# Four moves in the order of an attention layer: row sums, a third score slot, and maxima by twos

## The diff under test

The running sum's ones-product of pair 0's first half moves from the values that follow unit 9 to after those of unit 10, with its copy by ScalarE; the rounding of pair 2's bias for the maxima is issued in unit 9 in place of unit 10. The ones-product of each second half (pairs 0 to 3) is issued ahead of the values of unit 15 in place of behind them. In pair 5, the last, scores take three places in turn, the third of them the two first banks of `lot`. The eight maxima of pair 1 that are made in the values' stage use two banks a head pair (`maximum`, one reduction over both heads) at four points, two at each, in place of one bank a head (`head_maximum`) at eight points; counts of semaphores and the banks of the sums follow from that, and one rounding of pair 0's bias is issued one value tile earlier.

```diff
-V_AHEAD = [104 + 5 * n for n in range(IN_V)]
+V_AHEAD = [84, 106, 116, 126]
...
 def slot_at_unit(f, ug):
 
+    u = ug - units_before(0, LAST)
+    if f == 0 and u >= 0:
+        return u % 3
     return (ug + f) % 2
+
+
+def unit_ahead_in_slot(ug):
+
+    return ug - (3 if units_before(0, LAST) + 2 < ug < units_before(1, 0) else 2)
...
+    def score_at(slot):
+
+        return lot[:, 0:2, :] if slot == 2 else score[:, slot, :, :]
...
         if p == LAST:
-            return 0
-        return (2 * maxima_until(p + 1, 1) + 2) % 3 if h else 2
+            return 0 if h else 2
+        if p == LAST - 1 and h:
+            return 2
+        if h or p == 0:
+            return (2 * ((maxima_until(p + 1, 1) if h else maxima_until(p, 10)) - IN_V) + 2) % 3
+        return 2
...
-                if n == VN[0] - 7:
+                if n == VN[0] - 8:
                     bias_hi(0)
...
-                    if ahead and u == (9 if p else 10):
+                    if ahead and u == 9:
                         bias_first(0, p + 2)
...
-                    if u == (10 if p == LAST else 9):
+                    if u == 9 and 0 < p < LAST:
                         sums_copy(0, p, 0)
                     if u == SHIFT_AT and p < LAST:
                         bias_hi(p + 1)
+                    if u == 10 and p in (0, LAST):
+                        sums_copy(0, p, 0)
...
-                for n in range(IN_V):
-                    if V_AHEAD[n] == at:
-                        if n == 2:
-                            bias_lo(0)
-                        head_maximum(n)
+                if at == V_AHEAD[1]:
+                    bias_lo(0)
+                if at in V_AHEAD:
+                    for k in range(2):
+                        maximum(0, 1, 2 * V_AHEAD.index(at) + k)
...
                 elif ug >= 2:
-                    pe.wait_ge(prob_ok, ug - 1)
+                    if (f, p, u) == (0, LAST, 2):
+                        banks_free()
+                        maxima_read()
+                    else:
+                        pe.wait_ge(prob_ok, unit_ahead_in_slot(ug) + 1)
...
-                banks_free(int(u in (2, 10)))
+                banks_free(int(u in (2, 10) or (p, u) == (0, 11)))
...
-                    for e in range(IN_V):
-                        if V_AHEAD[e] == n * CT + i:
-                            head_maximum(e)
+                    if n * CT + i in V_AHEAD:
+                        for k in range(2):
+                            maximum(0, 1, 2 * V_AHEAD.index(n * CT + i) + k)
...
                             if e == SHIFT_AT - 3 and p < LAST:
-                                sums(0, p, 0)
+                                if p:
+                                    sums(0, p, 0)
                                 shift(0, p + 1)
                             values(0, p, e)
                     elif u == 1 and p:
                         for e in range(2 * QT - GROUPED, 2 * QT):
+                            if e == 2 * QT - 1 and p < LAST:
+                                sums(0, p - 1, 1)
                             values(0, p - 1, e)
-                        if p < LAST:
-                            sums(0, p - 1, 1)
                     elif p == LAST and u in (2, 10):
                         sums(0, p - (u == 2), int(u == 2))
+                    elif p == 0 and u == 10:
+                        sums(0, 0, 0)
```

More of the change, by code:

```diff
@@ L251, in max_no @@
 def max_no(f, p, k):
-    return f * 2 * QT + p * OWN_QT + k + 1
+    return f * (2 * QT + IN_V) + p * (OWN_QT if f else 2 * QT) + k + 1
 def max_of_layer_1(p):
-    return 2 * QT + (p + 1) * OWN_QT
+    return 2 * QT + IN_V + (p + 1) * OWN_QT
 PIECES = (8, 4, 4)
@@ L955, in exponential @@
                         act.wait_ge(sum_mm, part_no(0, LAST, e // QT))
-                nc.scalar.activation(prob_at(ug, keys, b - a), score[0:keys, slot_at_unit(f, ug), :, 0:b - a],
+                nc.scalar.activation(prob_at(ug, keys, b - a), score_at(slot_at_unit(f, ug))[0:keys, :, 0:b - a],
                                      ACT.Exp, scale=SCALE).then_inc(prob_ok, 1)
@@ L1169, in maximum @@
                 dve.wait_ge(max_mm, max_no(f, p, k))
+                if f == 0 and p and k == 0:
+                    dve.wait_ge(col_ok, p)
                 banks = mx if k % 2 == 0 else head_out
@@ L1172, in maximum @@
                 nc.vector.reduce_max(dst, banks[:, :, 0:b - a], AX.X).then_inc(max_ok, 1)
-                if f == 0 and k == UNITS[0] - 1:
+                if f == 0 and p == 0 and k == UNITS[0] - 1:
                     dve.wait_ge(max_ok, 2 * QT)
@@ L1181, in head_maximum @@
                 for h in range(2):
-                    dve.wait_ge(half_mm, 2 * n + h + 1)
-                    nc.vector.reduce_max(max_part[:, t, part, h:h + 1], lot[:, (2 * n + h) % 3, :], AX.X)\
+                    dve.wait_ge(half_mm, 2 * (n - IN_V) + h + 1)
+                    nc.vector.reduce_max(max_part[:, t, part, h:h + 1], lot[:, (2 * (n - IN_V) + h) % 3, :], AX.X)\
                         .then_inc(half_max_ok, 1)
                 if k == 2 * QT - 1:
-                    dve.wait_ge(half_max_ok, 2 * (n + 1))
+                    dve.wait_ge(max_ok, 2 * QT + IN_V)
+                    dve.wait_ge(half_max_ok, 2 * (n + 1 - IN_V))
                     columns(p)
@@ L1559, in head_pass @@
                 p, k = n // (2 * QT) + 1, n % (2 * QT)
-                no = 2 * n + h
+                no = 2 * (n - IN_V) + h
                 if e == 0:
@@ L1602, in out_of @@
                 def out_of(h):
-                    return score[0:keys, slot, h, 0:b - a]
+                    return score_at(slot)[0:keys, h, 0:b - a]
                 def score_pass(k, h):
```

## The computation

```python
# layer 0
q, k, v = heads(x @ Wq + bq), heads(x @ Wk + bk), heads(x @ Wv + bv)
attn = jnp.einsum('bqd,bkd->bqk', q, k) / np.sqrt(HD)
attn = (attn.reshape(b * NH, h, w, h, w) + rel_bias_h[:, :, :, :, None]
        + rel_bias_w[:, :, :, None, :]).reshape(b * NH, hw, hw)
attn = jax.nn.softmax(attn, axis=-1)
out = jnp.einsum('bqk,bkd->bqd', attn, v)
out = out.reshape(b, NH, h, w, HD).transpose(0, 2, 3, 1, 4).reshape(b, h, w, c)
return out @ Wp + bp
```

## The kernel as it stood

| | before |
|---|---|
| time, median of 3 runs (lowest, highest) | 745.04 us (668.0, 751.34) |
| time of the profiled execution | 667.29 us |
| span of the slowest core (of the fastest) | 665.5 us (660.7) |
| TensorE products busy, share of the span | 649.6 us, 98% |
| VectorE, ScalarE, GpSimd busy | 351.8, 275.7, 226.2 us |
| chain that ended last: TensorE, GpSimd | 81%, 10% |

### One profiled run, no edit

How to read it: one execution, slowest core, us unless ns; L and a number is a source line. 1 busy time by engine, 2 the same in 40 slices (tenths; PEclk the granted TensorE clock), 3 DMA queues, 4 the chain that set the end, 5 groups by cost and what they waited for, 6 DMA issues and landing times.

```text
span 665.5 us, 10311 instructions; the slowest of 8 cores (660.7 to 665.5 us)
## 1 busy us (share of the span) xinstructions
PE 649.6 (98%) x4144; PEld 465.8 (70%) x4144; DVE 351.8 (53%) x469; ACT 275.7 (41%) x323; POOL 226.2 (34%) x112
## 2 busy tenths in 40 slices
PE   9999999999999799999999999999999999999998
PEld 4677778888986365465565654457888988996676
DVE  5854443255456165574865741553667355516852
ACT  0543345233316556666665645551025211235530
POOL 0000000000006577788887879780020000005520
PEclk9999999999999789999999999999999999999999
DMA  8214544101035335163532526425502031121112
GB/s 251 86 47 174 153 160 117 49 30 48 1 64 92 56 73 100 30 109 57 93 67 42 103 59 151 105 84 165 184 21 63 33 94 51 48 54 56 37 48 95
DMA packets 51022, 55.68 MB, mean 84 GB/s; under 512 B 33824, under 2 KB 35872, under 8 KB 50976
## 3 DMA queue, kind: packets, MB, share of 16 engines
q1 hardware_dynamic: 50784, 54.91, 32.7%
q10 hardware_dynamic: 192, 0.13, 0.1%
HBM read 32.89 MB, written 7.91 MB: 61 GB/s over the span
## 4 chain that ended last, share of the span: by engine, by line
PE 81%; POOL 10%; ACT 3%; DMA 2%; issue 1%; DVE 1%; SPq 1%; POOLq 0%; ACTq 0%
PE score L1467 15%; PE score L1468 13%; PE score L1469 13%; PE lot L1675 12%; PE score L1615 11%; POOL acc L819 10%; PE lot L1540 7%; DMA raw<-weights 2%; PE lot L1695 2%; ACT prob L956 2%; PE lot L1504 1%; PE lot L1585 1%; PE lot L1467 1%; PE lot L1469 1%; PE lot L1468 1%
## 5 line engine op out<-in xcount | busy, mean ns | idle before, releaser
L819 POOL TENSOR_TENSOR acc<-acc,prob 128x1024 f32<-128x1024 f32 x68 | 167.5, 2464 | 28.8 <-ACT prob L956 20.3
L956 ACT ACTIVATE prob<-score 128x1024 f32<-128x1024 f32 (+4 forms) x126 | 113.9, 916 | 89.4 <-PE score L1615 88.3
L1183 DVE TENSOR_REDUCE max_part<-lot 128x1 f32<-128x512 f32 x160 | 104.2, 687 | 58.7 <-PE lot L1540 54.6
L1615 PE MATMUL score<-q_hi,k_both 64*128 64x512 f32 (+4 forms) x504 | 109.3, 390 | 2.1 <-ACT prob L956 2.1
L1675 PE MATMUL lot<-prob,v 128*64 128x512 f32 (+4 forms) x504 | 106.0, 555 | 0.0
L819 POOL TENSOR_TENSOR acc<-prob 128x1024 f32<-128x1024 f32 x12 | 28.6, 2384 | 204.5 <-ACT prob L956 186.1
L1615 PEld LDWEIGHTS score<-q_hi,k_both 64*128 64x128 f32 (+1 forms) x504 | 64.0, 186 | 27.1 <-issue 12.4
L1540 PE MATMUL lot<-k_both,q_hi 64*128 64x512 f32 (+2 forms) x240 | 76.8, 410 | 3.0 <-ACT b_hi L869 2.4
L1615 PE MATMUL score<-q_lo,k_both 64*128 64x512 f32 (+4 forms) x252 | 71.7, 367 | 0.0
L1675 PEld LDWEIGHTS lot<-prob,v 128*64 128x64 f32 (+1 forms) x504 | 32.3, 137 | 52.3 <-issue 39.8
L1084 DVE TENSOR_TENSOR w_lo<-raw,w_hi 128x1536 fp32r<-128x1536 f32 x22 | 40.9, 1858 | 51.7 <-ACT w_hi L845 51.7
(11 more groups left out here) (141 smaller groups left out, 1254.8 us busy)
## 6 DMA issues: line engine op xcount, KB each, us to landing
raw<-weights SPq DMA_DIRECT2D x24, 768.0 KB, 4.4
g_mem<-g SPq DMA_DIRECT2D x6, 1024.0 KB, 4.7
packed<-b_hi SPq DMA_DIRECT2D x96, 64.0 KB, 2.4
packed<-b_lo SPq DMA_DIRECT2D x96, 64.0 KB, 2.3
kept<-r_mem SPq DMA_DIRECT2D x24, 128.0 KB, 2.9
xr<-x_t SPq DMA_DIRECT2D x6, 512.0 KB, 4.6
xin<-x_t SPq DMA_DIRECT2D x5, 512.0 KB, 7.6
b_lo_raw<-g_mem SPq DMA_DIRECT2D x12, 128.0 KB, 4.0
```

The lines of the kernel that those rows point to most:

```text
L819: nc.gpsimd.tensor_tensor(acc[:, :, :], with_, now, ALU.add).then_inc(added, 1)
L956: nc.scalar.activation(prob_at(ug, keys, b - a), score[0:keys, slot_at_unit(f, ug), :, 0:b - a], ACT.Exp, scale=SCALE).then_inc(prob_ok, 1)
L1183: nc.vector.reduce_max(max_part[:, t, part, h:h + 1], lot[:, (2 * n + h) % 3, :], AX.X)\
L1615: return nc.tensor.matmul(out_of(h), w, x, start=(k == 0), stop=(k == parts - 1))
```

## Timing with the edit

Run time went down by 1.6%.

The kernel after took 656.99 us (median of 4), the kernel before 667.39 us at its lowest on the same chip; the ratio of the undisturbed runs is 0.9839, with a 95% interval of 0.981 to 0.9868. That is 1.6% faster, inside 2%. One run of after, at 677.56 us with two cores at a granted clock of 0.95, and the runs of before above 700 us are left out of the comparisons here; the median of the three runs of after that remain is 656.88 us.

What follows compares the result with a forecast made beforehand. TensorE, busy for 98% of the 665.5 us span, was taken as the bound. 665.5 - 4.8 - 4.8 - 1 - 1 + 0.9 = 654.8 us of span, plus 1.8 us, gave 656.6 us, range 652 to 663.

Steps and rivals of the forecast that it cites:

- The largest term: Pair 0: shift first, rounding earlier, sums later; 4.8 us off for two waits, another 4.8 us for core 1's lower clock.
- two credits of 1 us: Value stage and last pair: 1 us for maxima by twos, 1 us for the third place for scores.
- the one cost: Second-half sums ahead of the last unit's values meet GpSimd about half a microsecond earlier; charged 0.9 us.
- both waits: Pair 0: TensorE's 2.43 us wait for GpSimd's sum and unit 11's 2.36 us for the rounded bias go, 4.8 us.
- the clock on core 1: Behind pair 0's waits core 1 runs at a lower clock, core 0 does not; without the stall 4.8 us goes.
- Eight maxima by twos: Value stage: maxima enter and leave the value products four times, not eight; credited 1 us.
- The third place for scores: Takes about half of the 2.1 us for which scores wait on exponentials; credited 1 us.
- The rival: Earlier second-half sums wait 2 us in every later pair, clock falls behind two stalls: about 675 us; chance of slower 0.02.

## Review

### Why the total came out near the forecast, and which terms did not

The forecast was 656.6 us (652 to 663), within 2% of 668.0 us; it came to 656.99 us, ratio 0.9839. The largest term was right in cause and size. That the total is so close is luck beyond that: two credits of 1 us came to 1.6 us each, and the one cost, charged at 0.9 us, came to about 1.8 us, so the misses cancel.

**The main cause: pair 0's stall and the clock behind it.** In pair 0 TensorE waited 2.4 us for GpSimd's running sum, and 2.3 us more for a rounding on ScalarE that stood behind the copy of those sums and the shift's work; on four of eight cores of the profiled execution the clock then fell. Moving the sums and the rounding of pair 0 alone took the kernel from 667.35 to 658.61 us, 8.7 of about 10.5 us. The forecast took off both waits, 4.8 us: measured 4.73 us, on core 0, which had no lower clock. It took off 4.8 us for the clock on core 1, the slowest: that core took 51.48 us for pair 0's first part where core 0 took 46.68 us, 4.80 us more, and in the new kernel both take 42.0 us. The sums come 4.0 us later in TensorE's queue, not the forecast 5 us, and that was enough: GpSimd was done 1.6 us ahead of them. That the clock hangs on the stall was shown from the other side too: with the rounding moved and the sums left in place, the stall of 2.4 us stayed, the granted clock fell to 0.57 and 0.58 in the stretches behind it, and the kernel took 663.5 us. Both moves are needed; with the sums moved and the rounding left it took 661.03 us, with 1.7 us of waiting for the rounded bias.

**The granted clock behind the stall.** In the kernel before, core 1 had a granted clock of 1.00 up to the first stall and less behind it, while core 0, with the same two waits, stayed at 1.00. Stretches of core 1 (busy time and count by engine, then the granted clock, DMA share, GB/s):

```profile
222.00:226.00 4.00, 3.69 (x20) 2.47 (x22) 1.04 (x1) 0.38 (x1) 2.62 (x2) 0.59 0.37 58
226.00:230.00 4.00, 4.00 (x14) 1.30 (x11) 1.41 (x2) 1.06 (x1) 0.00 (x0) 0.55 0.03 6
...
234.00:238.00 4.00, 4.00 (x28) 3.73 (x26) 2.25 (x5) 2.39 (x3) 1.86 (x1) 0.70 0.13 21
```

A stretch at 0.55 is a mean of the two levels, 1.2 and 2.4 GHz. The page "TensorE: Matmul & The Clock Gate" of the Trainium skill says under What's actually happening that the lower level is the default and that activity releases it. Core 1 agrees: TensorE ran at the full level up to the stall, fell behind it, and came back to 1.00 (238 us on) while it was busy. Core 0 shows that such a stall does not always bring the fall.

**The step that failed: the second-half sums ahead of the last values.** The forecast charged 0.9 us for their meeting GpSimd half a microsecond earlier. With this move alone taken back the kernel took 655.12 us against 656.88 us, so the move costs about 1.8 us, twice the charge, and this part of the change loses time. The mechanism was half right. In pair 0 the sums do meet GpSimd: TensorE comes 0.9 us earlier and idles 0.93 us, and 1.0 us is lost there. But the meeting is not in the kernel before, where GpSimd was done 2.35 us ahead of TensorE; the other moves of pair 0 use that margin up (0.06 us is left with them alone). In the next three pairs the sums meet nothing, and the forecast had no term for what they cost there: about 0.14 us a pair, without any wait, for one more change between kinds of product. These places are 1.4 us together; the rest shows in no stage that the move touches, and its cause stays open.

**Eight maxima by twos.** The forecast credited 1 us for entering and leaving the value products four times in place of eight; the stage of the value products is 1.64 us shorter (70.05 to 68.41). Two maxima in a row take 1.56 us where one took 1.10 us, so each of the four trips that went saves about 0.4 us. I had seen the 1.10 us and not worked out the way in and out of it.

**The third place for scores.** In the last pair scores take three places in PSUM in turn, and the forecast credited 1 us, half of the listed 2.1 us of waits. From the last shift to the first output product it is 1.57 us less (51.35 to 49.78). Three runs of scores fell from 3.44, 4.39 and 3.45 us to 2.95, 3.85 and 2.94 us, 0.5 us each, while the wait that went from each was listed as 0.20 us. The list counts the idle time alone; the time lost around the wait was over twice that. The list itself fell by 0.6 us only (core 0: 2.1 to 1.5); 0.6 us of the rest is one wait in layer 1, and 0.9 us are four waits ahead of the last pair's third unit, where scores have two places as before.

**The rival.** Forecast as slower at 675 us if the earlier second-half sums waited 2 us in every later pair and the clock fell behind two of those: there was one such wait, of 0.9 us, in pair 0, and no clock fell. It counted five such waits; the change moves the second-half sums of four pairs, 0 to 3.

**The sum again, on core 1 of before against core 0 of after:** -1.6 (maxima), -9.5 (pair 0, 4.8 of it clock), +1.0 and +0.5 (sums ahead), -1.6 (third place) is -11.2 us, and the span went from 665.5 us on core 1 to 654.7 us, -10.8; the first value product came 0.3 us later.

### What to carry to other kernels

When the busiest engine idles for microseconds at one place, look at the granted clock right behind it on every core, and in more than one execution: the slowest core may pay the idle time twice, and a move that lets the engine do other work first gets both back. A wait in the list need not be what its removal brings: here three short ones, listed as 0.20 us, cost 0.5 us each, while the two long ones in pair 0 gave back the 4.73 us that they were listed with. A product moved ahead of others of another kind cost about 0.14 us each time, even where nothing waited. Before a consumer is moved earlier, look at how long its producer had been done, and look again after the other moves: here it was 2.35 us in the old kernel and 0.06 us once the stalls ahead of it were gone.

### What the runs showed that I had not expected

The same stall does not lower the clock on every core, and which cores fall changes from one execution to the next. Over the executions on record 3 to 6 of the eight cores fell with both stalls, 2.4 and 2.3 us; 4 to 8 did with the 2.4 us stall alone, and 2 or 3 with a wait of 1.7 us alone. In the eleven executions of kernels without these stalls no core is below 0.999. The lowest clock over the span repeats all the same: 0.992 with both stalls, 0.995 with the first alone and 0.997 with the wait of 1.7 us, in every one of these executions, so the slowest core, by which the time goes, paid each time. What each core lost went from 1.4 to 4.8 us. Why one core falls and another with the same waits doesn't, these runs don't tell.
